# A decoder layer's ramp: weight halves in another order, biases centred in two places, the gate ahead of the cross keys, and matmuls without a reader

## The diff under test

Seven edits of the first three steps: the low half of piece 4 is formed before that of piece 3 (`LOWS` names the order that the waits count by); the key bias is centred behind the first block's gate, the query bias ahead of the low half of piece 5, where both stood behind the second row statistics (`CENTRED` holds the counts to wait for); ScalarE's cast of piece 7 moves to the end of the second step; in the second step TensorE does the newer block's gate product before the older block's cross keys and values; and in the first step `warm` issues 10, 4 and 5 matmuls of 512 columns into a PSUM bank that nothing reads.

```diff
@@ -182,6 +182,7 @@
 
         LAGS = 4
         NSTAGE = 5
+        LOWS = (0, 1, 2, 4, 3, 5, 6, 7)
         EARLY = B - LAGS + 1
         ring = [xn[:, :], qeo[0][:, :, :, :].rearrange("p n e t -> p (n e t)"), kt[0][:, :, :].rearrange("p c n -> p (c n)")[:, 0:D],
                 v[0][:, :], gate[0][:, :]] + [scm[:, i * D:(i + 1) * D] for i in range(4)]
@@ -409,6 +410,7 @@
         pieces += [w_piece_of(c) for c in (C_XQ, C_XO)]
 
         POOL_CENTRED = (4, 5, 6)
+        CENTRED = {4: 2 * KC + 2, 5: 2 * KC + 4, "kv bias": 2 * KC + 6, 6: 2 * KC + 8, "q bias": 2 * KC + 10}
 
         def cent_means(n):
             m = POOL_CENTRED.index(n) * KC * HEADS
@@ -476,7 +478,7 @@
 
             def weights(n):
                 if n >= NSTAGE:
-                    sp.wait_ge(stage_lo, n - NSTAGE + 2)
+                    sp.wait_ge(stage_lo, LOWS.index(n - NSTAGE) + 2)
                 sp.dma_start(staged(n), pieces[n][0]).then_inc(stage_in[n % NSTAGE], 16)
 
             def load_x(n):
@@ -665,7 +667,7 @@
 
             def centre(n):
 
-                pool.wait_ge(cent, 2 * (KC + POOL_CENTRED.index(n) + 1))
+                pool.wait_ge(cent, CENTRED[n])
                 for i in range(pieces[n][3]):
                     w = heads(staged(n)[:, i, 0:D])
                     last = pool.tensor_tensor(w, w, per_head(cent_mean(n, i)), ALU.subtract)
@@ -702,7 +704,7 @@
                 after(pool, kv_ev, b, nth=1, per=2)
                 after(pool, kdca_in, b, nth=16, per=16)
                 if first(b, 0):
-                    pool.wait_ge(cent, 2 * (KC + len(POOL_CENTRED) + 1))
+                    pool.wait_ge(cent, CENTRED["kv bias"])
                 pool.tensor_tensor(kraw[:, :], kraw[:, :], bkv_sb[:, 0:D], ALU.add).then_inc(kb_r, 1)
 
             def v_bias(s):
@@ -916,7 +918,6 @@
                     split_hi(3)
                 if first(s[0], 1):
                     split_hi(6)
-                    split_hi(7)
 
             def v_out(s):
                 b, par, half = s
@@ -981,6 +982,8 @@
             def x2_hi(s):
                 after(act, x2_ps, s[0])
                 take(x2h[:, :, :], cols(c0), XS, x2h_r)
+                if first(s[0], 0):
+                    split_hi(7)
 
             def q_square(s):
                 b, par, half = s
@@ -1199,7 +1202,7 @@
 
 
             def second_kv():
-                pe.wait_ge(stage_lo, 4 + 2)
+                pe.wait_ge(stage_lo, LOWS.index(4) + 2)
                 pe.wait_ge(dca_split, 2)
                 for t in range(4):
                     ps = psum[2 + t // 2][:, (t % 2) * 512:(t % 2 + 1) * 512]
@@ -1212,7 +1215,12 @@
             def weights(b, n):
 
                 if isinstance(b, int) and b == 0:
-                    pe.wait_ge(stage_lo, n + 2)
+                    pe.wait_ge(stage_lo, LOWS.index(n) + 2 if n >= 0 else 1)
+
+            def warm(n):
+                unit = ident[:, :].bitcast(F16)[:, 0:P]
+                for i in range(n):
+                    nc.tensor.matmul(c1, unit, unit.unsqueeze(1).to_broadcast([P, 4, P]), start=True, stop=True)
 
             def a1_turn(s):
                 b, par, half = s
@@ -1221,6 +1229,8 @@
                 after(pe, xn_r, b)
                 after(pe, scm_r, b, nth=A0_MASK, per=MASKS, ago=1)
                 turn(a0, xn[:, :], xt_ps)
+                if first(b, 0):
+                    warm(10)
 
             def a1_kg1(s):
                 b, par, half = s
@@ -1232,6 +1242,8 @@
                         last = nc.tensor.matmul(a1[32 * k:32 * k + 32, 0:L], w[:, k, :], xt[:, k, :],
                                                 start=n == 0, stop=n == len(products) - 1)
                 last.then_inc(kg1_ps, 1)
+                if first(b, 0):
+                    warm(4)
 
             def a1_qk(s):
                 b, par, half = s
@@ -1252,6 +1264,8 @@
                 for c in range(2):
                     last = nc.tensor.matmul(a0[:, c * L:(c + 1) * L], wkg2_sb[:, c * P:(c + 1) * P], kg1[:, :], start=True, stop=True)
                 last.then_inc(kg2_ps, 1)
+                if first(b, 0):
+                    warm(5)
 
             def a1_v(s):
                 b, par, half = s
@@ -1455,8 +1469,12 @@
                 on(s[1], a2_turn)
                 on(s[0], a1_qk)
                 on(s[1], a2_wo)
-                on(s[1], b1_kv)
-                on(s[0], a1_g, range(KC))
+                if s[1] and first(s[1][0], 0):
+                    a1_g(s[0], range(KC))
+                    b1_kv(s[1])
+                else:
+                    on(s[1], b1_kv)
+                    on(s[0], a1_g, range(KC))
                 on(s[1], b1_x)
 
             def keep_busy(ps, n):
@@ -1711,8 +1729,7 @@
                 for i in range(pieces[n][3]):
                     last = dve.tensor_reduce(cent_mean(n, i), heads(staged(n)[:, i, 0:D]), AX.X, ALU.add)
                 last.then_inc(cent, 1)
-                m = KC + POOL_CENTRED.index(n)
-                dve.wait_ge(cent, 2 * m + 1)
+                dve.wait_ge(cent, CENTRED[n] - 1)
                 dve.tensor_scalar(cent_means(n), cent_means(n), 1.0 / DV, None, ALU.mult).then_inc(cent, 1)
 
             def split_low(n):
@@ -1731,12 +1748,13 @@
                 dve.wait_ge(dca_split, 1)
                 low(dca_l, dca32, XS, dca_h).then_inc(dca_split, 1)
 
-            def weights_cross():
+            def bias_kv():
                 dve.wait_ge(consts_b_in, 16 * len(consts_b))
-                n = KC + len(POOL_CENTRED)
-                centre_heads(heads(bkv_sb[:, 0:D]), cent_sums[:, 1, :], n + 1)
-                centre_heads(heads(bq_sb[:, :]), cent_sums[0:BROW, 0, :], n + 2)
-                dve.wait_ge(cent, 2 * n + 4)
+                centre_heads(heads(bkv_sb[:, 0:D]), cent_sums[:, 1, :], CENTRED["kv bias"] // 2)
+
+            def bias_q():
+                centre_heads(heads(bq_sb[:, :]), cent_sums[0:BROW, 0, :], CENTRED["q bias"] // 2)
+                dve.wait_ge(cent, CENTRED["q bias"])
                 dve.memset(row_w[:, :], WS / (BROW // 2))
                 dve.tensor_scalar(bq16[:, :], bq_sb[:, :], XS, None, ALU.mult).then_inc(bq_r, 1)
                 dve.wait_ge(bq_r, 1)
@@ -1834,6 +1852,8 @@
             def a1_gate_floor(s):
                 after(dve, gf_r, s[0], nth=1, per=2)
                 dve.tensor_scalar(ge[:, :], gf[:, :], GATE_FLOOR, None, ALU.max).then_inc(gf_r, 1)
+                if first(s[0], 0):
+                    bias_kv()
 
             def a2_mask(s, part):
                 if part == D0_MASK:
@@ -1850,6 +1870,7 @@
                 after(dve, oth_r, s[0])
                 low(otl[:, :, :], cols(b0), XS, oth[:, :, :]).then_inc(otl_r, 1)
                 if first(s[0], 0):
+                    bias_q()
                     split_low(5)
 
             def a2_residual(s):
@@ -1861,16 +1882,14 @@
                 b, par, half = s
                 wait_apart(x1_r, b + 1)
                 row_stats(1, x_all[:, seq(b)], b)
-                if first(b, 0):
-                    weights_cross()
 
             def b1_ctx(s):
                 b, par, half = s
                 after(dve, cth_r, b)
                 low(ctl[:, :, :], ctx32[par][:, :, :], XS, cth[:, :, :]).then_inc(ctl_r, 1)
                 if first(b, 0):
+                    split_low(4)
                     split_low(3)
-                    split_low(4)
                 if first(b, 1):
                     split_low(7)
```

## What the kernel has to compute

```python
x = x + gated_linear_attention(_layernorm(x))    # 16 blocks of 128 x 512, 16 heads
x = x + cross_attention(_layernorm(x), ctx_1024) # keys and values of ctx[:, :112], and of the last 16 rows
x = x + mixture_of_experts(_layernorm(x))        # 4 experts, top 2, capacity 512

# in cross_attention:
kv_dca = (y_dca @ Wkv_dca + bkv_dca)             # the second context, 16 rows of each block
q = _ln((x @ Wq + bq), qn_w, qn_b)               # layer norm per head of 32
kv = [y_main @ Wk + bk, y_main @ Wv + bv]        # k = _ln(k), v
ctx = attn(q, k, v) + attn(q, k_dca, v_dca)
return ctx @ Wo + bo
```

## Where the time went without the edit

| | |
|---|---|
| time, median of 3 runs | 966.75 us (966.6 to 967.64) |
| profiled execution | 966.36 us, its span 964.6 us |
| busy, whole span | PE 93%, DVE 70%, POOL 50%, ACT 47% |
| busy, 10 to 70 us (60 us) | PE 41.69, DVE 49.66, ACT 33.46, POOL 30.00 us |
| granted TensorE clock, 30 to 40, 40 to 50, 50 to 60 us | 0.85, 0.84, 0.96 |
| granted clock, 60 to 70, 70 to 80, 80 to 90, 90 to 100 us | 0.89, 0.77, 0.66, 1.00 |
| busy, 100 to 140 us (40 us) | PE 38.77, DVE 33.56, ACT 24.04, POOL 33.35 us |

### One profiled run, no edit

The page is one execution under the profiler, slowest core; times in us unless marked ns, Lnnn a source line. Parts: engine busy times, 40 slices in busy tenths (PEclk is TensorE's granted clock), DMA queues, the critical chain, the costliest instruction groups (busy, mean ns, idle before and its releaser), DMA issues.

```text
span 964.6 us, 19636 instructions
## 1 busy us (share of the span) xinstructions
PE 892.6 (93%) x7569; PEld 509.4 (53%) x7569; DVE 675.8 (70%) x1313; ACT 448.9 (47%) x748; POOL 482.8 (50%) x558
## 2 busy tenths in 40 slices
PE   1788999999999999999999898899999999999996
PEld 1455666666666666666666554444444444444442
DVE  6887888778887888778887749665554554445962
ACT  3645655666566665666566634222323333232210
POOL 1658877788778877788772420110620010004833
PEclk9988999999999999999999999999999999999998
DMA  7613000000000000000022026222462244236683
GB/s 271 191 55 139 5 20 17 21 3 18 16 18 13 8 18 16 18 3 18 16 69 91 12 69 259 88 88 88 118 188 88 93 169 130 87 114 202 195 258 103
DMA packets 42415, 81.90 MB, mean 85 GB/s; under 512 B 11778, under 2 KB 12098, under 8 KB 42370
## 3 DMA queue, kind: packets, MB, share of 16 engines
q1 hardware_dynamic: 37378, 66.58, 20.9%
q0 software_dynamic: 4992, 14.70, 5.3%
HBM read 67.62 MB, written 13.65 MB: 84 GB/s over the span
## 4 chain that ended last, share of the span: by engine, by line
PE 52%; POOL 24%; DVE 11%; issue 7%; ACT 3%; DMA 1%; POOLq 1%; SPq 0%; DVEq 0%; ACTq 0%
PE ps L1184 15%; PE ps L1186 15%; PE ps L1185 15%; POOL hrs L664 9%; POOL pr L724 4%; PE ps L1190 3%; POOL rstd L652 2%; POOL dk L680 1%; PE ps L1356 1%; POOL kraw L706 1%; POOL pr L726 1%; POOL od L698 1%; POOL vx L712 1%; POOL x_all L717 1%; POOL gate L692 1%
## 5 line engine op out<-in xcount | busy, mean ns | idle before, releaser
L1157 ACT ACTIVATE big<-ps 128x512 f32<-128x512 f32 x64 | 38.2, 597 | 226.4 <-PE ps L1186 226.4
L664 POOL TENSOR_TENSOR hrs<-hve,neg_half 128x16 f32<-128x16 f32 x43 | 133.4, 3103 | 3.4
L2218 DVE TENSOR_SCALAR big<-big 128x512 f16<-128x512 f32 x64 | 27.9, 435 | 109.2 <-ACT big L1157 105.9
L1184 PE MATMUL ps<-big,w1h 128*128 128x512 f16 x256 | 97.1, 379 | 0.8 <-DVE big L1695 0.8
L1184 PE MATMUL ps<-w2h,big 128*128 128x512 f16 x256 | 97.0, 379 | 0.2 <-DVE big L1695 0.2
L1185 PE MATMUL ps<-w2l,big 128*128 128x512 f16 x256 | 97.1, 379 | 0.0
L1186 PE MATMUL ps<-big,w1l 128*128 128x512 f16 x256 | 97.1, 379 | 0.0
L1185 PE MATMUL ps<-big,w1h 128*128 128x512 f16 x256 | 97.0, 379 | 0.0
L1186 PE MATMUL ps<-w2h,big 128*128 128x512 f16 x256 | 97.0, 379 | 0.0
L820 POOL DMA_INDIRECT y_fetched<-y_scratch,idx_get x32 | 39.3, 1228 | 96.8 <-DMA y_scratch<-big 87.4
L803 POOL DMA_INDIRECT big<-x_scratch,token_of x16 | 16.7, 1046 | 136.8 <-PE ps L1190 77.6
(11 more groups left out here) (342 smaller groups left out, 2399.9 us busy)
## 6 DMA issues: line engine op xcount, KB each, us to landing
wst<-in_w SPq DMA_DIRECT2D x28, 1024.0 KB, 5.3
x_scratch<-xn SPq DMA_DIRECT2D x16, 256.0 KB, 2.1
y_fetched<-in_w SPq DMA_DIRECT2D x4, 1024.0 KB, 14.5
out<-x_all SPq DMA_DIRECT2D x4, 1024.0 KB, 6.8
pr<-in_w_attn SPq DMA_DIRECT2D x3, 1024.0 KB, 8.3
x_all<-in_w_attn SPq DMA_DIRECT2D x3, 1024.0 KB, 11.4
x_all<-in_x SPq DMA_DIRECT2D x1, 3072.0 KB, 11.4
y_scratch<-big SPq DMA_DIRECT2D x12, 256.0 KB, 4.4
```

Source lines behind the costliest of these rows:

```text
L664: pool.tensor_tensor(hrs[n][:, :], hve[n][:, :], neg_half[:, :], ALU.pow).then_inc(hdev[n], 1)
L1157: act.activation(hg[f % 2], psum[f % 2][:, 512:1024], ACT.Gelu, scale=UN).then_inc(hg_r, 1)
L1184: nc.tensor.matmul(o, lh, rh, start=first, stop=False)
```

## Forecast, written ahead of the run

Queue order was taken to bound the first 75 us, TensorE nearly always busy behind it. Savings of 2.3 and 2.6 us, 4.9 at most, were cut to about 3, giving 963.8 us, range 961.2 to 966.4.

## Timing with the edit

The kernel needs nearly the same time, 0.38% less.

The changed kernel takes 964.78 us (median of 13 runs, 961.63 to 965.41) against 966.98 us for the kernel before, run beside it (13 runs, 964.19 to 970.8). The ratio is 0.9962, with a 95% interval of 0.9945 to 0.998; the two medians by themselves give 0.9977, inside that interval. The profiled execution took 965.29 us, its span 963.6 us against 964.6. It is one of the longer of the 13, so a lead read from this one pair of traces is a lower figure than the ratio's.

What follows compares the result with a forecast made beforehand.

Steps and rivals of the forecast that it cites:

- The second context's projection starts about 2.3 us sooner: Second context's projection in the ramp: with the low halves swapped, TensorE's 3.19 us wait for its weights shortens by about 2.3 us.
- The biases give 2.6 us more: VectorE, 61.48 to 66.48 us: moving both biases takes 1.3 + 1.3 = 2.6 us off the decayed queries' path.
- the sum of 4.9: Most the ramp could save: about 2.3 us from the second context's projection plus 2.6 us from the biases.
- About 3 us are kept, as the second normalised turn stands ahead of the next scores: TensorE's queue before the next scores: cross keys, their eviction and that turn follow the late low half, leaving about 3 us.
- The gate fills TensorE while the cross keys' low half is late: Second step on TensorE: the gate product occupies it while VectorE's low half for the cross keys is late; no separate size.
- The added matmuls overrun their waits by some 3 us: First step: 19 low-clock matmuls, 8.2 us, delay values and gate; with half the other gain lost, 968.5 us; slower side 0.08.
- What the ramp saves reaches the end almost whole: After the first 75 us TensorE is nearly always busy, so the ramp's saving should shift the rest almost whole.
- the reserve of 1.9 us: The part of the 4.9 us at most that the prediction did not count when it kept about 3 us.

## Afterwards

### Why the prediction was right, and where a step missed

The main cause: VectorE forms the low half of the second context's weights first. With that swap alone the kernel took 963.53 us, a ratio of 0.9964 (0.9949 to 0.9979) to the kernel before, against 0.9962 (0.9945 to 0.998) for the whole change; with the rest of the change but the old order it was 0.998 (0.9966 to 0.9994), and with biases, gate and cast alone 0.9996 (0.9982 to 1.0009). The traces show the way: in the three kernels with the old order TensorE stood 3.2 to 3.6 us for these weights, its granted clock fell to 0.50 behind the wait, and the projection took 6.9 us; in the four with the new order it stood 0.7 to 1.8 us, the clock stayed at 1.00, and the projection took 5.2 us.

- *The second context's projection starts about 2.3 us sooner.* It started 2.0 us sooner (46.95 to 44.96 us) and the clock held, which was not counted: 5.2 us instead of 6.9. So the turn behind it, TensorE's transpose of the gated rows, came 3.7 us sooner (53.83 to 50.15). This step was mis-sized low.
- *The biases give 2.6 us more.* On VectorE's queue it was nearly so: the key bias fitted its wait, and with both parts the decayed queries came 4.3 us sooner, near the sum of 4.9. (The 1.34 us that VectorE had to spare ahead of the residual were 0.67 once the order was swapped.) On the path it gave nothing beside the order: with the order alone they came 3.7 us sooner and the third step started at 65.35 us, with the whole change at 65.41. This term should have been nought once the order was swapped.
- *About 3 us are kept, as the second normalised turn stands ahead of the next scores.* This was right: that turn (TensorE's transpose of the rows for the cross queries) began at 64.9, 64.8 and 64.8 us in the kernel before, the changed one and the one with the order alone. So what went was the wait of 2.75 us for the decayed keys behind it, and the third step started 2.92 us sooner, 68.33 to 65.41. Two reasons were given, the late low half of the cross keys, and GpSimd's centring with ScalarE's copies; each held the turn in another kernel. With the order alone GpSimd's centring ran to 59.14 us and two casts of ScalarE behind it to 62.95, so ScalarE began the normalised rows at 63.90 us, as in the kernel before (64.06). In the changed kernel one of these casts, 1.9 us, had left, but the cross keys came late behind the query bias, and the rows began at 63.97. So what the moved cast freed, the moved query bias spent; the new order and the moved cast with the query bias in its old place were not run.
- *The gate fills TensorE while the cross keys' low half is late.* The gate ran there, but TensorE still waited 1.32 us for that low half and 1.48 us for the normalised rows. With biases, gate and cast alone the later keys helped to move the turn from 64.9 to 67.5 us, which ate their gain.
- *The added matmuls overrun their waits by some 3 us* (the way to the slower side, 968.5 us). The waits were 4.15, 1.15 and 0.79 us, so 8.2 us of them would have overrun by 2.1. They took 6.8 us, since the last nine ran at the high clock, and the first values began 0.1 us later than before. Without them the kernel took 963.37 us, a ratio of 0.9971 (0.9956 to 0.9985): no worth that can be measured on top of the rest.
- *What the ramp saves reaches the end almost whole.* This step missed in the traced pair. A lead of 4.47 us at the third step's gated turn was 1.78 us at its residual, for TensorE had stood 3.39 us, the granted clock fell to 0.50, and 44 of the 48 matmuls behind it started 0.107 us apart instead of 0.056. It was 1.07 us at the end. Without the added matmuls the clock in the traced execution fell earlier, where TensorE was not last, and 4.08 us of lead came through; with the order alone 2.98 us at the third step's start were 3.13 at the end. The Trainium skill, page "TensorE: Matmul & The Clock Gate", section "Wait — 56ns, not 53.3ns?", gives 106.7 ns between starts of 128-column matmuls cold and 55.6 ns warm; these rows agree.

The predicted 963.8 us lies 1.0 us from the measured 964.78 us. That it lies so near is partly luck: the bias term of 2.6 us gave nothing and the reserve of 1.9 us took most of it out of the sum, and the clock's return in the second step was left out while its loss in the third was too.

What stays open: how often the clock falls on TensorE's path in the third step. One trace of each kernel can't tell it. The mean granted clock of each execution tells only the sum of its falls: of 35 executions of the kernel before, four with a mean of 0.992 took 963.8 to 964.9 us, and 31 with 0.986 to 0.989 took 965.5 to 968.8. Filling that one wait with 14 matmuls gave 0.9966 (0.9953 to 0.998), no more than the changed kernel; in the traced run the clock had fallen before it and the fillers held the gated turn back by 2.0 us.

### What to carry to other kernels

Where two savings shorten the same queue, look for what stands next in the consumer's queue: here the turn ahead of one wait of 2.75 us stayed where it was, held by another engine, and the first saving took that wait, however much the second freed on VectorE. In a ramp, first swap equal pieces of work so that the one with a stalled reader comes first; it adds no work, and here it gave 0.9964 alone where biases, gate and cast together gave 0.9996. Don't judge edits of a microsecond by one trace where the clock falls at another wait each time: read the milestone ahead of the fall, and time several runs. Behind 100 us the one trace of the order alone led by 2.90 us and that of biases, gate and cast by 2.55, though only the first of these kernels is faster by an interval clear of 1.

### What the runs showed of the hardware

The place where TensorE's clock falls in the third step moved between traces of kernels that differ little: in the changed kernel the granted clock was 0.50 from 85.0 to 91.8 us, without the added matmuls from 67.1 to 70.5 and from 77.3 to 84.2 us. What a fall costs depends on whether TensorE is last there: 2.7 us of lead in the first trace, and 0.3 us in the second, where TensorE still stood 0.82 us for GpSimd at the gated turn (it came 0.39 us later than in the changed kernel, and the third step had begun 0.10 later). Executions of one kernel differ too: in 35 of the kernel before the mean granted clock ranged from 0.986 to 0.992, and the four at 0.992 were the fastest. The Trainium skill, page "TensorE: Matmul & The Clock Gate", section "What's actually happening", says that the number of cold matmuls varies from run to run of one kernel; these means go with that, though no run here shows the clock to be the only cause of the spread.

The query bias took 4.5 us in its new place (53.66 to 58.17) and 3.6 in the old one (62.80 to 66.44). VectorE's centring of it was 1.05 us instead of 0.68 while GpSimd centred weights beside it (52.81 to 57.50 us). With the order alone GpSimd was idle beside most of that work (60.71 to 63.51 us), and the whole query bias took 2.75 us (59.97 to 62.72). GpSimd is slowed as well: its centring of piece 6 took 6.1 us in the kernel before and with the order alone, where VectorE formed the cross keys' low half meanwhile, and 4.7 us in the changed kernel, where that came after. The Trainium skill, page "SBUF — State Buffer", section "Who interferes with whom", says that a VectorE instruction with two SBUF inputs contends with a GpSimd one that reads SBUF; these durations agree.
